# The experts by halves of the tokens, with the second attention's preparation between them

## The diff under test

The experts become 16 steps: experts 0 to 7 for tokens 0 to 511, then 0 to 7 again for tokens 512 to 1023, each step loading and splitting its weights. Their space shrinks to the second half of the arena; the gate's values, done by step 1, lie in the first. Keys and values of the second attention's batch 0, keys of batch 1, q of the first half of the tokens and the maxima of batch 0 are computed between the steps. The layer norm and q of the second half of the tokens follow inside the attention's first pair of batches. SyncE stacks batch 0's keys in step 4 and loads context in step 9; ScalarE's queue regroups q in step 10. Batch 1's keys are stacked once the last step's matmuls are done. The constant rows are written by GpSimd, for the first attention at the kernel's start. The values' bias is no longer taken through the output projection and added to x by eight VectorE operations; it is the bias of the ScalarE copy `o_T`. The output bias is added after batch 0's maxima, and the split of the key weights moves ahead.

```diff
+        xn_late = q_rest[:, NTOK // 2:NTOK].rearrange("p (t c) -> p t c", c=D)
...
+        def compact(e, g):
+
+            half = slice(NTOK // 2 * g, NTOK // 2 * g + NTOK // 2)
+            for slot, part in enumerate(Q_SLOT):
+                e.dma_start(q_compact[slot:QROWS:SLOTS, :, half], q_parts[:, part, half]).then_inc(d_qc[g], 16)
+
+        def act_compact(ac):
+            ac.wait_ge(s_qs, 3)
+            compact(ac, 0)
+
         def sp_xattn(sp, L):
             b0 = Bt(L, 0, 0)
-            sp.wait_ge(s_xnT, 2 * LN_OF[f"x{L}"] + 1)
-            chunk = 0
-            for g, ahead in ((0, 1), (1, NCH)):
-                for j in range(chunk, ahead):
-                    sp_stack(sp, b0, j)
-                chunk = ahead
-                sp.wait_ge(s_qs, 2 * L + g + 1)
-                half = slice(NTOK // 2 * g, NTOK // 2 * g + NTOK // 2)
-                for slot, part in enumerate(Q_SLOT):
-                    sp.dma_start(q_compact[slot:QROWS:SLOTS, :, half], q_parts[:, part, half]).then_inc(d_qc[g], 16)
-            for j in range(NCH):
-                sp_ctx(sp, b0 + 2, j)
-            for n in range(2):
-                sp.dma_start(arena[QROWS:SROWS, n * HALF:n * HALF + HALF], a["ones"]).then_inc(d_ones, 16)
+            if L == 0:
+                sp.wait_ge(s_xnT, 2 * LN_OF["x0"] + 1)
+                for g, chunks in ((0, range(1)), (1, range(1, NCH))):
+                    for j in chunks:
+                        sp_stack(sp, b0, j)
+                    sp.wait_ge(s_qs, g + 1)
+                    compact(sp, g)
+                for j in range(NCH):
+                    sp_ctx(sp, b0 + 2, j)
+            else:
+                sp.wait_ge(m_dn, 2 * E_)
...
+                if first and L:
+                    sp.wait_ge(s_qs, 4)
+                    compact(sp, 1)
...
         def pe_xattn(pe, L):
             b0, after = Bt(L, 0, 0), AFTER[L]
-            pe_keys_ahead(pe, b0, range(1 + L, NCH))
-            pe.wait_ge(s_qf, 2 * L + 2)
-
-            nc.tensor.matmul(ps[:, MX, 0:D], b_v[L][:, 0:1].broadcast_to([128, 128]), w_o[L][:, :],
-                             start=True, stop=True).then_inc(s_vbp, 1)
-            pe_keys_ahead(pe, b0 + 1, range(2))
-            for j in range(NCH):
-                wait(pe, s_V, nth(4, b0, j - 2))
-                pe_V(pe, b0, j, PVB + j % 2)
-            pe.wait_ge(s_vb, L + 1)
-
-            for u in range(UNITS):
-                pe_max(pe, b0, u, ahead=True)
-                if u in (PAIRS // 2, PAIRS + PAIRS // 2):
-                    pe_K_ahead(pe, b0 + 1, 2 + u // PAIRS)
-            pe_mrow(pe, b0)
+            if L == 0:
+                pe_keys_ahead(pe, b0, range(1, NCH))
+                pe.wait_ge(s_qf, 2)
+                pe_keys_ahead(pe, b0 + 1, range(2))
+                for j in range(NCH):
+                    wait(pe, s_V, nth(4, b0, j - 2))
+                    pe_V(pe, b0, j, PVB + j % 2)
+                for u in range(UNITS):
+                    pe_max(pe, b0, u, banks=AHEAD_BANKS)
+                    if u in (PAIRS // 2, PAIRS + PAIRS // 2):
+                        pe_K_ahead(pe, b0 + 1, 2 + u // PAIRS)
+                pe_mrow(pe, b0)
+            else:
+                pe.wait_ge(m_y, STEPS)
             pe.wait_ge(s_kf, nth(4, b0 + 1, 3))
             pe.wait_ge(s_V, nth(4, b0, 3))
-            pe.wait_ge(d_ones, 32 * (L + 1))
+            pe.wait_ge(s_ones, 2 * L + 1)
...
+                        if t == 0 and b.off and first and L:
+                            pe_q(pe, 1, 1, bank=PREP)
...
+                        if t == NKT - 1 and first and L and b.off == 0:
+                            pe.wait_ge(s_V, nth(4, b + 1, 3))
+                            pe_ln(pe, LN_OF["x1"], 1, bank=PREP)
...
-            nc.scalar.activation(o_T[:, :], ps[:, PREP, 0:128], ACT.Copy).then_inc(s_onT, 1)
+            nc.scalar.activation(o_T[:, :], ps[:, PREP, 0:128], ACT.Identity, bias=b_v[b.L][:, 0:1]).then_inc(s_onT, 1)
...
+        def dve_wkr(v, L):
+            v_link(v, nc.vector.tensor_copy(w_kr[L][:, 0, :], w_k[L][:, :]))
+            nc.vector.tensor_tensor(w_kr[L][:, 1, :], w_k[L][:, :], w_kr[L][:, 0, :], ALU.subtract).then_inc(s_wr, 1)
+
         def dve_xattn(v, L):
             b0 = Bt(L, 0, 0)
-            for g in range(2):
-                half = slice(NTOK // 2 * g, NTOK // 2 * g + NTOK // 2)
-                v.wait_ge(s_qf, 2 * L + g + 1)
-                v_link(v, nc.vector.tensor_copy(q_parts[:, 0, half], q_full[:, half]))
-                v_link(v, nc.vector.tensor_tensor(q_rest[:, half], q_full[:, half], q_parts[:, 0, half], ALU.subtract))
-                v_link(v, nc.vector.tensor_copy(q_parts[:, 1, half], q_rest[:, half]))
-                nc.vector.tensor_tensor(q_parts[:, 2, half], q_rest[:, half], q_parts[:, 1, half], ALU.subtract).then_inc(s_qs, 1)
+            if L == 0:
+                for g in range(2):
+                    dve_qparts(v, 0, g)
+                for u in range(UNITS):
+                    dve_red(v, b0, u, banks=AHEAD_BANKS)
+                dve_mpart(v, b0)
+                dve_mrow(v, b0)
+            else:
+                dve_stats(v, 1)
+                dve_normed(v, LN_OF["x1"], 1)
             dve_bias(v, LN_OF[f"x{L}"], b_o[L])
-            v.wait_ge(s_vbp, L + 1)
-            for t in range(TILES):
-
-                last = nc.vector.scalar_tensor_tensor(out=x_tok[:, t, :], in0=ps[:, MX, 0:D], scalar=keep[:, t:t + 1] if L else 1.0,
-                                                      in1=x_tok[:, t, :], op0=ALU.mult, op1=ALU.add)
-            last.then_inc(s_vb, 1)
-            v_link(v, nc.vector.tensor_copy(w_kr[L][:, 0, :], w_k[L][:, :]))
-            nc.vector.tensor_tensor(w_kr[L][:, 1, :], w_k[L][:, :], w_kr[L][:, 0, :], ALU.subtract).then_inc(s_wr, 1)
-            for u in range(UNITS):
-                dve_red(v, b0, u, ahead=True)
-            dve_mpart(v, b0)
-            dve_mrow(v, b0)
...
+                        if t == 4 and first and b.off and L:
+                            dve_qparts(v, 1, 1)
...
+        def pool_ones(po, L, n):
+
+            nc.gpsimd.memset(arena[QROWS:SROWS, n * HALF:n * HALF + HALF], ONES_BF).then_inc(s_ones, 1)
+            po.wait_ge(s_ones, 2 * L + n + 1)
...
+            if L == 0:
+                po.wait_ge(d_qc[0], 16 * SLOTS)
+                po.wait_ge(s_k3, nth(4, b0, 3))
+                pool_qmax(po, b0)
+                for j in range(NCH):
+                    pool_split(po, b0 + 1, j)
+                pool_qcur(po, b0)
+                pool_qmax(po, b0 + 1)
+            else:
+                po.wait_ge(m_up, 4 * STEPS)
             for j in range(2):
                 pool_low(po, b0 + 2, j)
+            if L:
+                po.wait_ge(s_cl, nth_split(b0 + 2, 1))
+                pool_ones(po, L, 1)
...
-        w_1 = [carve(512 * n, HID) for n in range(2)]
-        w_2 = [carve(1024 + 512 * n, HID).rearrange("h (c f) -> h c f", c=HC) for n in range(2)]
-        hT = [carve(2048 + 2048 * n, 2048).rearrange("h (c n) -> h c n", c=HC) for n in range(2)]
+        w_1 = [carve(HALF + 512 * n, HID) for n in range(2)]
+        w_2 = [carve(HALF + 1024 + 512 * n, HID).rearrange("h (c f) -> h c f", c=HC) for n in range(2)]
+        hT = [carve(HALF + 2048 + 2048 * n, 2048).rearrange("h (c n) -> h c n", c=HC) for n in range(2)]
...
-            def pair(i):
-                for n in range(2):
-                    e = i * 2 + n
-                    start, start_b = e * (D * HID), e * HID
-                    if i == 0:
-                        sp.wait_ge(g_arena, 1)
-                    else:
-                        wait(sp, m_w, i * 2 + (n - 1))
-                    sp.dma_start(w_1[n], at(flat1, start, D * HID).rearrange("(c h) -> c h", h=HID)).then_inc(d_w1[n], 16)
-                    if i:
-                        wait(sp, m_dn, i * 4 + (2 * n - 2))
-                    sp.dma_start(w_2[n], at(flat2, start, D * HID).rearrange("(h c f) -> h c f", h=128, c=HC)).then_inc(d_exp[n], 16)
-                    sp.dma_start(b_1[n][:, :], at(flatb, start_b, HID).rearrange("(h c) -> h c", c=HC)).then_inc(d_exp[n], 16)
-            experts(pair)
+            for s in range(STEPS):
+                e, n = s % E_, s % 2
+                if s == 0:
+                    sp.wait_ge(g_arena, 1)
+                wait(sp, m_w, s - 1)
+                sp.dma_start(w_1[n], at(flat1, e * (D * HID), D * HID).rearrange("(c h) -> c h", h=HID)).then_inc(d_w1[n], 16)
+                wait(sp, m_dn, s - 1)
+                sp.dma_start(w_2[n], at(flat2, e * (D * HID), D * HID).rearrange("(h c f) -> h c f", h=128, c=HC)).then_inc(d_exp[n], 16)
+                sp.dma_start(b_1[n][:, :], at(flatb, e * HID, HID).rearrange("(h c) -> h c", c=HC)).then_inc(d_exp[n], 16)
+                if s == 4:
+                    sp.wait_ge(g_b2, 1)
+                    for j in range(NCH):
+                        sp_stack(sp, Bt(1, 0, 0), j)
+                if s == 9:
```

(272 more changed lines are left out.)

72 lines of the change are left out of this document (27 added, 45 removed).

## The program it belongs to

```python
x = x + xattn0(LN(x), ctx)       # 16 heads of 8, over 1601 context rows per batch
x = x + linear_attention(LN(x))  # per batch, causal
x = x + moe(LN(x))               # 8 experts 128 -> 512 -> 128, gelu, top 2 of a softmax gate
x = x + xattn1(LN(x), ctx) * (mask == 0)
x = x + gaussian_span_attention(LN(x))
x = x + conv_ffn(LN(x))

def xattn(xn, ctx):              # softmax with its true row maximum taken off
    q, k, v = xn @ Wq + bq, ctx @ Wk + bk, ctx @ Wv + bv
    return softmax(q k^T / sqrt(8)) v @ Wo + bo
def moe(xn):
    sel = normalised top 2 of softmax(xn @ Wg + bg)
    return sum_e sel[e] * (gelu(xn @ W1[e] + b1[e]) @ W2[e] + b2[e])
```

## The kernel as it stood

| | before |
|---|---|
| median of three runs | 1226.88 us |
| the profiled execution, and its span | 1226.19 us, 1224.4 us |
| busy: PE, DVE, ACT, POOL | 1086.8, 840.5, 816.6, 612.3 us |
| granted clock, mean | 0.929 |
| share of the chain that ended last: PE, DVE, ACT, SyncE's queue, DMA | 78%, 9%, 3%, 3%, 2% |
| 590 to 620 us (experts): PE busy, granted clock | 30.00 us, 1.00 |
| 680 to 690 us (prologue of the second attention): PE busy, granted clock | 2.18 us, 0.50 |

### Its profile

One profiled execution on the slowest core, in us unless ns is written; L12 is line 12 of the kernel. 1 busy time (PEld: TensorE's weight loads), 2 busy tenths in 40 slices (PEclk: granted clock), 3 DMA queues, 4 the chain that ended last, 5 costly groups with the idle time before them and its releaser, 6 DMA issues.

```text
span 1224.4 us, 34177 instructions
## 1 busy us (share of the span) xinstructions
PE 1086.8 (89%) x14149; PEld 775.6 (63%) x14150; DVE 840.5 (69%) x1748; ACT 816.6 (67%) x1166; POOL 612.3 (50%) x564
## 2 busy tenths in 40 slices
PE   4599999999999997669997599999999999995644
PEld 2277777777777764349994277777777777764523
DVE  4677777777777766572117677777777777847567
ACT  3288888887888765343443288888788888774645
POOL 3767767776767600131104666777775777401400
PEclk9699999999999998879999699999999999996666
DMA  5864545445445440011114854544454544300000
GB/s 149 169 142 123 133 127 133 122 126 130 130 125 132 105 114 2 2 44 35 35 27 108 160 138 126 133 129 124 121 135 123 138 123 126 83 2 1 1 1 18
DMA packets 143467, 119.27 MB, mean 97 GB/s; under 512 B 47624, under 2 KB 128656, under 8 KB 143248
## 3 DMA queue, kind: packets, MB, share of 16 engines
q1 hardware_dynamic: 143312, 117.08, 38.1%
HBM read 34.66 MB, written 0.52 MB: 29 GB/s over the span
## 4 chain that ended last, share of the span: by engine, by line
PE 78%; DVE 9%; ACT 3%; SPq 3%; DMA 2%; issue 2%; POOL 2%; POOLq 0%; ACTq 0%; DVEq 0%
PE ps L441 18%; PE ps L415 16%; PE ps L429 15%; PE ps L395 7%; PE ps L389 5%; PE ps L1149 5%; PE ps L1137 3%; DMA arena<-k_parts 2%; SPq L292 2%; PE ps L456 1%; PE ps L378 1%; ACT probs L589 1%; PE ps L349 1%; DVE arena L1471 1%; POOL arena L1411 1%
## 5 line engine op out<-in xcount | busy, mean ns | idle before, releaser
L670 DVE TENSOR_REDUCE row_max<-ps 128x1 f32<-128x401 f32 (+1 forms) x1024 | 577.1, 573 | 160.1 <-PE ps L415 138.4
L589 ACT ACTIVATE probs<-ps 128x1024 f32<-128x1024 f32 (+1 forms) x416 | 425.7, 1023 | 91.0 <-PE ps L429 81.0
L415 PE MATMUL ps<-arena,q_max 96*128 96x401 bf16 (+1 forms) x1024 | 349.9, 346 | 19.2 <-DMA arena<-k_parts 14.1
L441 PE MATMUL ps<-probs,v_sb 128*18 128x128 f32 x6656 | 263.0, 276 | 0.7 <-ACT probs L589 0.7
L429 PE MATMUL ps<-q_cur,arena 112*128 112x128 bf16 (+1 forms) x3328 | 256.6, 220 | 0.0
L429 PEld LDWEIGHTS ps<-q_cur,arena 112*128 112x128 bf16 (+1 forms) x3328 | 219.4, 99 | 37.0 <-issue 10.4
L765 POOL TENSOR_TENSOR k_rest<-k_rest,k_parts 128x512 f32<-128x512 f32 (+1 forms) x128 | 122.2, 955 | 167.2 <-ACT k_rest L573 166.2
L441 PEld LDWEIGHTS ps<-probs,v_sb 128*18 128x18 f32 x6656 | 146.5, 97 | 82.2 <-issue 71.3
L415 PEld LDWEIGHTS ps<-arena,q_max 96*128 96x128 bf16 x1024 | 101.9, 100 | 131.1 <-issue 104.8
L603 POOL TENSOR_TENSOR ctx_r<-ctxT,ctx_r 128x512 fp32r<-128x512 f32 x84 | 107.1, 1276 | 136.0 <-ACT ctx_r L597 136.0
L395 PE MATMUL ps<-w_v,ctxT 128*128 128x128 f32 (+1 forms) x832 | 129.3, 276 | 3.4 <-ACT v_sb L582 3.4
(11 more groups left out here) (238 smaller groups left out, 1029.4 us busy)
## 6 DMA issues: line engine op xcount, KB each, us to landing
arena<-k_parts SPq DMA_DIRECT2D x576, 128.0 KB, 2.7
ctxT<-in_ctx SPq DMA_DIRECT2D x96, 256.0 KB, 3.0
arena<-in_w SPq DMA_DIRECT2D x16, 256.0 KB, 2.9
arena<-k_parts SPq DMA_DIRECT2D x192, 16.2 KB, 1.9
q_compact<-q_parts SPq DMA_DIRECT2D x24, 128.0 KB, 2.4
arena<-in_ones SPq DMA_DIRECT2D x4, 400.2 KB, 10.3
ctxT<-in_ctx SPq DMA_DIRECT2D x32, 32.5 KB, 2.2
x_tok<-in_x SPq DMA_DIRECT2D x1, 512.0 KB, 4.3
```

The source lines that it names most:

```text
L415: nc.tensor.matmul(ps[:, max_bank(u, ahead), 0:n], q_max[b.par][:, p, :, :], k_stack[b.par][0:QROWS, p, c0:c0 + n], start=True, stop=True) ...
L441: last = nc.tensor.matmul(ps[32 * j:32 * j + VW, PVB, 128 * s:128 * s + 128], v_sb[b.par][0:KT[t], t, p, :], probs[0:KT[t], buf_of(b, t), ...
L589: nc.scalar.activation(probs[0:KT[t], buf_of(b, t), :].rearrange("k (a c) -> k a c", a=2), SC[buf_of(b, t)][0:KT[t], :, :], ACT.Exp).then_ ...
L670: nc.vector.tensor_reduce(row_max[:, j, p:p + 1], ps[:, max_bank(u, ahead), 0:MAX_PART[j][1]], axis=AX.X, op=ALU.max).then_inc(s_red, 1)
```

## Measured

Run time went up by 0.94%.

The kernel became slower: 1238.9 us median of four runs (1236.57 to 1241.42) against 1227.49 (1226.48 to 1228.54) for the kernel before on the same chip, a ratio of 1.0094, interval 1.0069 to 1.012. The profiled execution took 1236.57 us, its span is 1234.8. The predicted time was 1220.5, the range ended at 1234.

The account below looks back on a forecast made before the run. It saw TensorE mostly waiting in the second prologue and fully busy in the experts. Gains of 38.6, 2 and 4 us against costs of 15.5, 15.5, 2, 3 and 2 summed to -6.6: 1220.5 us, range 1207 to 1234.

Parts of the forecast that it names:

- The gap between the experts' last matmul and the second loop's first: Second attention's prologue: TensorE's 45.6 us gap shrinks to a short tail of 7 us, gaining 38.6.
- The start of the first loop: First prologue: without the 6.1 us wait for a stack DMA behind the constant rows, a gain of 4 us.
- the 2 us tried that the prediction took off for the clock: Second prologue: 2 us more gained, since the clock has less time to fall.
- The experts with the moved work: Experts, TensorE busy: 15.5 us of moved work, 15.5 of stall, 2 of lower clock and 3 of small waits added.
- 15.5 of work: Experts: key chunks 4.5 us, value matmuls 3.3, norm and q 2, maxima 5.5 on a busy TensorE, given as 15.5.
- 15.5 of stall: Experts: step 5's weights ready 22.5 us after step 4 begins, TensorE wants them after 7; a stall of 15.5.
- 2 of clock: Experts, with the stall over step 5's weights: about 2 us more at the lower clock.
- 3 of small waits: Experts: GpSimd's fill before step 2's split, batch 0's maxima, and a weight chain of 7 us against 6.35 add 3.
- The expert bias's issue: SyncE, step 5's weights: 1.55 us to issue the expert bias, part of their delay.
- those for step 5's weights: Experts: 16 us of stack issue, 1.55 of bias issue, 2.9 to land, 2.3 for GpSimd's split; some 22.5 us.
- The late q parts and norm inside the loop cost 2: Second attention's loop: the late q parts and norm moved into it add 2 us.
- The stated way to the slower side (slow fills by GpSimd): GpSimd's fills over 10 us each delay first keys and step 2; about 1235 us; chance of slower 0.25.

## Looking back

### Why the prediction was wrong

The prediction added up to 6.6 us less than the kernel before and put the kernel at 1220.5 us; it took 1238.9 against 1227.5, 11.4 us more. **The main cause of the slower time is inside the second attention's loop, a wait of GpSimd that the change made costly: it accounts for about 9 of the 11.4 us.** The layer norm and q of the second half of the tokens moved into the first pair of batches, but GpSimd still waits for that half's regrouped q right behind this pair, four batches of the loop before it first reads it. It stood idle for 14.1 us, TensorE then for 8.2, and the batch took 36.1 us instead of 25.7. With that one wait moved to just ahead of the first pair of batches in which the data is read, and nothing else touched, the batch took 25.7 us again and the kernel 1229.9 us, a ratio of 1.0018 to the kernel before (interval 1.0 to 1.0035) where the changed kernel's is 1.0094.

- **The gap between the experts' last matmul and the second loop's first, predicted to shrink from 45.6 to 7 us: right.** It is 6.0 us, and ended by the first stack DMA of batch 1, as argued.
- **The start of the first loop, predicted 4 us earlier: right in direction, 5.9 measured.** The 6.1 us wait for a DMA behind the constant rows is gone from the trace. The rows' fill and the moved biases were not tried one by one, so their shares are not shown. Nor was the 2 us tried that the prediction took off for the clock.
- **The experts with the moved work, predicted to take 36 us longer (15.5 of work, 15.5 of stall, 2 of clock, 3 of small waits): right in the sum and in the mechanism.** They took 148.2 us instead of 110.8, 37.5 more. The stall was 14.0 us, and the "up" behind it ran at 4.48 us instead of 3.02. It was caused as forecast: with the 24 stack DMAs issued in four parts, each behind the next weights, the wait vanished, the experts took 15.8 us less (17.5 were forecast for stall and clock) and the kernel 1221.8 us. They were still 21.7 us longer than before, where 18.5 were forecast for work and small waits: two sizes off, in opposite ways, that cancel. The expert bias's issue was taken at 1.55 us from a single row; most take 0.43. Two of the sums were rounded loosely: the terms given for the moved work make 15.3 us, not 15.5, and those for step 5's weights 22.75, not 22.5; the weights were ready after 21.5. Up to the second loop's first matmul the prediction's terms make 8.6 us less than before, and 7.5 less were measured.
- **"The late q parts and norm inside the loop cost 2": this step failed.** The loop lost 17.9 us, from 7.5 ahead at its first matmul to 10.4 behind at the end. The step was priced by the busy time that moved, and not by who waits for its result and what stands ahead of it in SyncE's order. GpSimd waits for six DMAs, SyncE issues these behind key stacks, and the last of those stacks waits for GpSimd's own last split. From the issues alone (3.8 us for a group of six, twice) and a landing of 2.4 the wait is about 10 us at the least. A late split of q was not the reason: the data were ready 23 us before SyncE issued them.
- **A second part of the same step:** VectorE's split of q, 2.3 us of work when alone, stood in a row in a loop that feeds on VectorE's maxima. It took 3.9 us, TensorE waited 3.3, and batch 1 took 32.0 us instead of 25.6. With the four operations two tiles apart the wait fell to 0.6 us, the batch took 29.0 us and the kernel 1235.2; this gain of some 3.5 us is shown by the batch in the trace, while by the times alone it is not clear of noise (ratios to the kernel before of 1.005 to 1.0082 against 1.0069 to 1.012). What makes up the other 3.4 us of the batch stays open.
- **The stated way to the slower side (slow fills by GpSimd) did not happen.** A fill took 5.4 us, half of the 10 us from which it would have hurt, and the first keys were not held up. The kernel became slower by another way.

Of the three edits the spread of the stack DMAs gave the most, 17 us, more than the late wait's 9. The stall that it removes was in the prediction's sum, though, and with it the changed kernel is still 7.5 us ahead when the second loop starts; what turned the forecast over was the loop. With all three edits the kernel took 1211.0 us, 1.3% under the kernel before.

On the stall, the Trainium skill's page Perfetto Trace Analysis, section What "DMA-bound" means, names as two separate limits the DMA engines and the DMA sequencer, an issuing sequencer whose track is solid, where the profiled window is the making of descriptors and not the move of data. The trace agrees: SyncE issued 24 DMAs in 16.0 us without a gap, while from 565 to 581 us the DMA engines were 0.64 busy, less than the 0.74 that they reached without a stall when the same DMAs were spread. What SyncE does within an issue no run shows.

### What to carry to other kernels

When work is moved out of a prologue into a loop, look up every wait for its result and every engine's order ahead of that result: a wait that was free behind the prologue can close a ring of engines that wait for each other, and costs whole groups of issues (14.1 us here). Put a wait where the data is first read, not where it used to be known to be there. Count a queue's issues as work in its engine's order (16.0 us for 24 of these DMAs) and issue what the next step needs ahead of bulk that can wait; and where an engine feeds TensorE through two banks, put extra work on it one operation at a time.

### What the runs showed of the hardware

- Two idle waits of TensorE of 8.2 and 14.0 us left it at the lower clock: from 581 to 587 us and from 769 to 772 us the granted clock is 0.50, 1.2 GHz. Twelve "up" matmuls that began at this clock took 4.48 us, 3.02 at 2.4 GHz.
- GpSimd's fill of 16 partitions by 6404 f32 columns took 5.43 us, 0.85 ns a column; an add with a broadcast zero over 128 by 512 took 0.86 to 1.04 us, about twice as much a column.
- The four operations that split q cost 0.43, 0.69, 0.43 and 0.69 us alone. In batch 1, beside GpSimd's split of the keys, they took 0.54, 1.42, 1.21 and 0.69. The Trainium skill's page SBUF — State Buffer, section Who interferes with whom, says that a cast of VectorE, or an operation of it with two inputs in SBUF, can be held up by one of GpSimd that reads SBUF, and `tensor_reduce` not. The rows agree, GpSimd's two operations ran from 727.9 to 730.5 us; a maximum from 726.9 to 727.5 us, beside the GpSimd operation just before these (726.64 to 727.80), kept its 0.57 us.
